# Two-layer cross-attention: scores for the maxima in row strips of the array

### What does this kernel compute?

```python
# layer 0
query = split(q @ Wq.T + bq); key = split(k @ Wk.T + bk); value = split(v @ Wv.T + bv)
score = einsum('bhqd,bhkd->bhqk', query, key) / sqrt(16)
score = where(mask, -inf, score)
o = merge(softmax(score) @ value) @ Wo.T + bo
x = layernorm(residual + o) * gamma + beta
# layer 1, on that x
scores = where(causal, einsum('bhqd,bhkd->bhqk', Q_, K_) / 4, -1e9)
att_h = layernorm(merge(softmax(scores) @ V_) + q) * ln_g + ln_b
return gelu(att_h @ W1.T + b1) @ W2.T + b2 + att_h
```

### What was edited?

The coarse scores of a quarter are now made in two groups `g` of two banks each (`psS`, then `psA`). A group takes heads by strips of 32 rows of the array: strip `2g + b` goes to bank `b`, with one product of 128 columns for each half of the channels, so `kb_hi` holds two heads' keys per strip in 128 columns. The mask is added first, with 64 rows per bank and 256 columns; in layer 0 the upper and the lower 64 rows serve one bank each, for which the mask is also loaded to rows 0 to 63 (that memset goes). VectorE reduces a group of two half-filled banks at once. The first use of `psA` in a tile waits for the low half of the queries. Layer 1's variance product stands behind the fourth quarter's scores of layer 0 instead of ahead of them. Before the first real work, `hold_clock` does 12 idle products instead of 17, and that of the third step writes `psP` and waits for nothing.

```diff
--- before.py
+++ after.py
@@ -64,8 +64,8 @@
 
 
 CCOL, at = {}, 0
-for _n, _w in (("ident", P), ("select", PAIRS * P), ("tile", HC * KEYS),
-               ("head", HC), ("half", 2 * DH), ("causal", KEYS)):
+for _n, _w in (("ident", P), ("select", PAIRS * P), ("tile", 4 * KEYS),
+               ("head", 2), ("half", 2 * DH), ("causal", KEYS)):
     CCOL[_n] = (at, _w)
     at += _w
 NCONST = at
@@ -91,8 +91,8 @@
         for j in range(2):
             sel[2 * p + j, j * KEYS:(j + 1) * KEYS] = 1.0
             sel[MROW:, j * KEYS:(j + 1) * KEYS] = 4.0 * np.eye(KEYS)
-    part("tile")[MROW:] = np.tile(np.eye(KEYS), (1, HC))
-    part("head")[:] = r[:, None] // DH == np.arange(HC)[None]
+    part("tile")[:] = np.tile(np.eye(KEYS), (2, 4))
+    part("head")[:] = r[:, None] // DH % 2 == np.arange(2)[None]
     part("half")[:] = r[:, None] // KEYS == np.arange(2 * DH)[None] // DH
     part("causal")[MROW:] = np.where(np.arange(KEYS)[:, None] > np.arange(KEYS)[None], -BIG, 0.0)
     return c
@@ -190,14 +190,14 @@
         w2_hi, w2_lo = weight("w2", FG, D)
         kt_hi = [sb(f"kt{l}_hi", [P, KC, B, KEYS], F32R) for l in range(2)]
         v2 = [sb(f"v2_{l}", [P, B, D]) for l in range(2)]
-        kb_hi = [sb(f"kb{l}_hi", [P, KC, HC * KEYS], F32R) for l in range(2)]
+        kb_hi = [sb(f"kb{l}_hi", [P, KC, 2 * KEYS], F32R) for l in range(2)]
         ks = [sb(f"ks{l}", [P, PAIRS, P], F32R) for l in range(2)]
         vb = [sb(f"vb{l}", [P, PAIRS, 2 * DH]) for l in range(2)]
         ident = sb("ident", [P, P])
         ones = sb("ones", [P, P], F32R)
-        head, half = sb("head", [P, HC]), sb("half", [P, 2 * DH])
+        head, half = sb("head", [P, 2]), sb("half", [P, 2 * DH])
         select = sb("select", [P, PAIRS, P], F32R)
-        tile_id = sb("tile_id", [P, HC * KEYS], F32R)
+        tile_id = sb("tile_id", [P, 4 * KEYS], F32R)
         vec = sb("vec", [P, NVEC])
         eps = sb("eps", [P, 1])
         wo_mean = sb("wo_mean", [P, KC])
@@ -318,6 +318,10 @@
         def normalised(l, tail):
             return last_n0 if tail and l == 0 else n[l][:]
 
+        def max_bank(g):
+
+            return psS if g == 0 else psA
+
         def w2_bank(ty):
 
             return psA if ty is None else psP
@@ -353,7 +357,8 @@
 
                 wait_alone(sp, sync_passed, (mask_ready, t.count(1, 0)))
                 src = maskT[t.batch(), :, tok] if isinstance(t.i, int) else maskT[bass.ds(t.batch(), 1), :, tok].rearrange("b k s -> (b k) s")
-                sp.dma_start(mask_raw[MROW:, :], src).then_inc(loaded["mask"], 16)
+                for rows in (slice(0, MROW), slice(MROW, P)):
+                    sp.dma_start(mask_raw[rows, :], src).then_inc(loaded["mask"], 16)
 
             def stack_queries(l, t, tx):
 
@@ -535,7 +540,7 @@
                     last.then_inc(kv_ready, 1)
 
             pe.wait_ge(ones_set, 1)
-            hold_clock(psS[:, 0, :], 17)
+            hold_clock(psS[:, 0, :], 12)
             pe.wait_ge(loaded["wk0"], 16)
             pe.wait_ge(loaded["ctx"], 16)
             for m in range(KC):
@@ -591,16 +596,25 @@
                 tok = slice(i * P, (i + 1) * P)
                 masked = l == 0 or (t.half == 0 and i == 0)
                 nm = nm0 if l == 0 else nm1
-                for c in range(KC):
+                for g in range(2):
+                    bank = max_bank(g)
                     if i > 0:
-                        wait(pe, mx_ready[l], t.count(SUB * KC, KC * (i - 1) + c + 1))
-                    last = pe.matmul(psS[:, c, :], q_hi[l][:, c, tok], kb_hi[l][:, c, :], start=True, stop=not masked)
+                        wait(pe, mx_ready[l], t.count(SUB * 2, 2 * (i - 1) + g + 1))
+                    elif g == 1:
+                        wait(pe, q_lo_ready[l], t.count(KC, KC))
                     if masked:
-                        last = pe.matmul(psS[:, c, :], nm[:, tok], tile_id[:], start=False, stop=True)
+                        for b in range(2):
+                            rows = slice(MROW * b, MROW * (b + 1)) if l == 0 else slice(MROW, P)
+                            pe.matmul(bank[:, b, 0:4 * KEYS], nm[rows, tok], tile_id[rows, :], start=True, stop=False)
+                    for c in range(KC):
+                        for b in range(2):
+                            rows = slice(QROW * (2 * g + b), QROW * (2 * g + b + 1))
+                            last = pe.matmul(bank[:, b, 2 * KEYS * c:2 * KEYS * (c + 1)], q_hi[l][rows, c, tok], kb_hi[l][rows, c, :],
+                                             start=not masked, stop=not masked or c == KC - 1)
                     last.then_inc(sn_ready[l], 1)
 
             def turn_max(l, t, tx, ty):
-                wait(pe, mx_ready[l], t.count(SUB * KC, SUB * KC))
+                wait(pe, mx_ready[l], t.count(SUB * 2, SUB * 2))
 
                 if l == 0 and ty is None:
                     pe.wait_ge(kt_lo_ready, KC)
@@ -832,14 +846,13 @@
                 if tx.half == 0:
                     wait(pe, kb_ready[0], KB * tx.batch() + KC)
                 for i in range(SUB):
+                    scores_max(0, tx, i)
                     if i == SUB - 1 and tv is not None:
                         wait(pe, dev_step[0], ty.count(2, 1))
                         wait(pe, sqsum_ready[1], tv.count(1, 1))
                         statistic(psF[:, 1, :], zsum[:], var_ready[1])
-                    scores_max(0, tx, i)
                     if third and i < SUB - 1:
-                        wait(pe, q_lo_ready[0], tx.count(KC, KC))
-                        hold_clock(psA[:, 0, :], 3)
+                        hold_clock(psP[:, 0, :], 3)
                     if first and i == 0:
                         pe.wait_ge(loaded["wv0"], 16)
                         pe.wait_ge(ctx_doubled, 1)
@@ -930,7 +943,7 @@
                                    bias=col(f"bk{l}", m)).then_inc(kt_hi_ready, 1)
 
             keys_hi(0, psF)
-            act.wait_ge(set_up, 3)
+            act.wait_ge(set_up, 2)
 
             def weights_q1():
 
@@ -1127,7 +1140,6 @@
         def _(dve):
 
             dve.memset(eps[:], EPS).then_inc(set_up, 1)
-            dve.memset(mask_raw[0:MROW, :], 0).then_inc(set_up, 1)
             dve.memset(f(nm1[:]), 0.0).then_inc(set_up, 1)
             dve.memset(f(ones[:]), 1.0 / D).then_inc(ones_set, 1)
             for l in range(2):
@@ -1226,10 +1238,11 @@
                     dve.tensor_tensor(c0[:, m, :], psA[:, m, :], c0[:, m, :], ALU.add).then_inc(c0_copied, 1)
 
             def maximum(l, t, i):
-                for c in range(KC):
+                for g in range(2):
                     if t is not None:
-                        wait(dve, sn_ready[l], t.count(SUB * KC, KC * i + c + 1))
-                        dve.tensor_reduce(mx[l][:, i, c * HC:(c + 1) * HC], psS[:, c, :].rearrange("p (h k) -> p h k", k=KEYS),
+                        wait(dve, sn_ready[l], t.count(SUB * 2, 2 * i + g + 1))
+                        dve.tensor_reduce(mx[l][:, i, :].rearrange("p (c r h) -> p r c h", c=KC, h=2)[:, 2 * g:2 * (g + 1)],
+                                          max_bank(g)[:, :, 0:4 * KEYS].rearrange("p b (c h k) -> p b c h k", c=KC, k=KEYS),
                                           AXX, ALU.max).then_inc(mx_ready[l], 1)
 
             def normalise(l, t, cs=range(KC)):
@@ -1402,7 +1415,7 @@
 
             def mask_rows(t):
 
-                wait_alone(pool, gpsimd_passed, (loaded["mask"], t.count(16, 16)), (st_ready[0], t.count(PAIRS, 0)))
+                wait_alone(pool, gpsimd_passed, (loaded["mask"], t.count(32, 32)), (st_ready[0], t.count(PAIRS, 0)))
                 pool.tensor_scalar(nm0[:], mask_raw[:], -BIG, 0.0, ALU.mult, ALU.add).then_inc(mask_ready, 1)
 
             def blocks(l, t):
@@ -1416,9 +1429,9 @@
                 for c in range(KC):
                     src = f(kt_hi[l][:, c]).rearrange("p b s -> p (b s)")
                     src = src[:, b * KEYS:(b + 1) * KEYS] if isinstance(b, int) else src[:, bass.ds(b * KEYS, KEYS)]
-                    pool.tensor_tensor(kb_hi[l][:, c, :].rearrange("p (h s) -> p h s", h=HC),
-                                       src.unsqueeze(1).to_broadcast([P, HC, KEYS]),
-                                       head[:].unsqueeze(2).to_broadcast([P, HC, KEYS]), ALU.mult).then_inc(kb_ready[l], 1)
+                    pool.tensor_tensor(kb_hi[l][:, c, :].rearrange("p (h s) -> p h s", h=2),
+                                       src.unsqueeze(1).to_broadcast([P, 2, KEYS]),
+                                       head[:].unsqueeze(2).to_broadcast([P, 2, KEYS]), ALU.mult).then_inc(kb_ready[l], 1)
 
             def value_blocks(l, b):
                 pool.wait_ge(v2_ready, l + 1)
@@ -1437,7 +1450,7 @@
             pool.wait_ge(loaded["x"], 16)
             rounded(x_hi[:], x_raw[:, 0]).then_inc(x_split, 1)
             constant("tile", tile_id[:])
-            pool.wait_ge(set_up, 3)
+            pool.wait_ge(set_up, 2)
             mask_rows(Tile(0, 0))
```

### What does the profiler show before the change?

One profiled execution on the slowest core, in us unless ns is written; L12 is line 12 of the kernel. 1 busy time (PEld: TensorE's weight loads), 2 busy tenths in 40 slices (PEclk: granted clock), 3 DMA queues, 4 the chain that ended last, 5 costly groups with the idle time before them and its releaser, 6 DMA issues.

```text
span 525.3 us, 7145 instructions
## 1 busy us (share of the span) xinstructions
PE 496.8 (95%) x2318; PEld 337.0 (64%) x2318; DVE 331.2 (63%) x461; ACT 301.6 (57%) x459; POOL 203.8 (39%) x160
## 2 busy tenths in 40 slices
PE   8799698978999999999999999999999999899997
PEld 7556356655767677675767686667676776426776
DVE  4648756486748773887568764977487748834211
ACT  2166251627883687448863887278836884347580
POOL 6207003630563337611843076505633351005462
PEclk9999895989999999999999999999999999959999
DMA  8952614060505350343116240615051500600011
GB/s 259 231 181 52 167 36 103 0 163 0 121 3 125 95 124 15 83 122 83 41 41 158 62 96 0 162 40 120 3 127 49 121 4 0 158 4 0 1 41 40
DMA packets 36511, 42.40 MB, mean 81 GB/s; under 512 B 15634, under 2 KB 19348, under 8 KB 36484
## 3 DMA queue, kind: packets, MB, share of 16 engines
q1 hardware_dynamic: 34788, 41.07, 30.9%
q10 hardware_dynamic: 1696, 1.00, 0.8%
HBM read 11.41 MB, written 5.24 MB: 32 GB/s over the span
## 4 chain that ended last, share of the span: by engine, by line
PE 75%; DVE 6%; POOL 5%; ACT 5%; issue 4%; SPq 3%; DMA 1%; POOLq 0%; DVEq 0%; ACTq 0%
PE psP L468 9%; PE psP L470 8%; PE psP L469 8%; PE psS L630 6%; PE psS L597 5%; PE psA L475 4%; PE psA L477 4%; PE psA L476 4%; PE psF L742 3%; PE psF L646 3%; PE psS L634 3%; PE psP L646 3%; PE psF L649 3%; PE psP L649 2%; SPq L369 2%
## 5 line engine op out<-in xcount | busy, mean ns | idle before, releaser
L1479 POOL TENSOR_TENSOR h_lo<-h_f,h_hi 128x512 fp32r<-128x512 f32 x64 | 86.4, 1365 | 167.8 <-ACT h_hi L976 167.5
L1232 DVE TENSOR_REDUCE mx<-psS 128x8 f32<-128x512 f32 x128 | 82.4, 685 | 23.8 <-PE psS L597 12.9
L995 ACT ACTIVATE probs<-psS 128x512 f32<-128x512 f32 x128 | 70.3, 594 | 44.4 <-PE psS L634 18.3
L597 PE MATMUL psS<-kb_hi,q_hi 128*128 128x512 f32 x128 | 55.9, 471 | 4.0 <-DVE mx L1232 2.0
L630 PE MATMUL psS<-qs,ks 128*128 128x512 f32 x120 | 50.7, 438 | 5.7 <-DMA qs<-q_lo 5.3
L468 PE MATMUL psP<-n_hi,w_hi 128*128 128x512 f32 x128 | 52.4, 409 | 1.1 <-DVE n_lo L1272 0.6
L970 ACT ACTIVATE h_f<-psP,b1f 128x512 f32<-128x512 f32 x64 | 44.0, 687 | 12.9 <-PE psP L470 8.9
L469 PE MATMUL psP<-n_lo,w_hi 128*128 128x512 f32 x128 | 50.2, 392 | 0.0
L470 PE MATMUL psP<-n_hi,w_lo 128*128 128x512 f32 x128 | 50.1, 392 | 0.0
L630 PEld LDWEIGHTS psS<-qs,ks 128*128 128x128 f32 x120 | 23.1, 192 | 28.4 <-issue 12.4
L468 PE MATMUL psP<-h_hi,w_hi 128*128 128x512 f32 x96 | 40.8, 425 | 0.0
(11 more groups left out here) (171 smaller groups left out, 1063.9 us busy)
## 6 DMA issues: line engine op xcount, KB each, us to landing
qs<-q_hi SPq DMA_DIRECT2D x128, 128.0 KB, 2.4
qs<-q_lo SPq DMA_DIRECT2D x64, 128.0 KB, 2.4
x_raw<-in_xT SPq DMA_DIRECT2D x8, 512.0 KB, 4.2
outT<-res SPq DMA_DIRECT2D x16, 256.0 KB, 2.1
raw_w<-in_w1T SPq DMA_DIRECT2D x1, 1024.0 KB, 7.0
raw_w<-in_w2T SPq DMA_DIRECT2D x1, 1024.0 KB, 9.5
ks<-kt_hi_scratch SPq DMA_DIRECT2D x28, 32.0 KB, 2.0
raw_wq<-in_wqT SPq DMA_DIRECT2D x2, 256.0 KB, 4.5
```

The source lines that it names most:

```text
L597: last = pe.matmul(psS[:, c, :], q_hi[l][:, c, tok], kb_hi[l][:, c, :], start=True, stop=not masked)
L995: act.activation(probs[:, p % NPB, :], psS[:, p % 2, :], ACT.Exp, scale=SCALE).then_inc(pr_ready[l], 1)
L1232: dve.tensor_reduce(mx[l][:, i, c * HC:(c + 1) * HC], psS[:, c, :].rearrange("p (h k) -> p h k", k=KEYS), AXX, ALU.max).then_inc(mx_ready[ ...
L1479: pool.tensor_tensor(h_lo[:, g, :], h_f[:, g % NHF, :], f(h_hi[:, g, :]), ALU.subtract).then_inc(h_lo_ready, 1)
```

### How fast was the old version?

| what | value |
|---|---|
| time, median of 3 (lowest, highest) | 525.11 us (523.93, 526.98) |
| the profiled execution's own time | 527.35 us |
| its span in the trace | 525.3 us |
| TensorE (PE) busy | 496.8 us, 95% |
| weight loads (PEld) | 337.0 us, 64% |
| VectorE (DVE) busy | 331.2 us, 63% |
| ScalarE (ACT) busy | 301.6 us, 57% |
| GpSimd (POOL) busy | 203.8 us, 39% |
| mean granted TensorE clock | 0.968 of full speed |
| chain that ended last, shares | PE 75%, DVE 6%, POOL 5%, ACT 5%, issue 4%, SPq 3%, DMA 1% |

### What did the forecast say?

TensorE was taken as the bound: 16 us saved on quarters and about 2 us from key blocks and warm-up, less 2 us and 4 us of waits and less gain in unhidden steps, net about -12 us: 513 us, range 502 to 536.

### Faster or slower?

The kernel now needs 6.2% more time.

The kernel takes 557.07 us after the change (median of 4 runs, 555.66 to 558.96) and 524.52 us before it (median of 4): the ratio is 1.0616, 95% interval 1.0588 to 1.0643. It is 32.5 us slower, where 513 us was forecast.

The account below looks back on a forecast made before the run.

Parts of the forecast that it names:

- TensorE is the bound in the steady steps: Steady steps: TensorE bounds the kernel where the change acts, busy 11.97 of 12 us in one stage, 95% overall.
- products and loads of different strips overlap: Scores for the maxima: the change pays only if products in different row strips overlap, weight loads included; expected, not fully.
- about 0.55 us a quarter in layer 0: Layer 0's scores for the maxima: twelve short products take about 0.55 us a quarter instead of 0.93, saving 0.38.
- The row it went by: Profile row behind the overlap estimate: eight weight loads for different column strips took 0.16 us together; row strips expected alike.
- layer 1's quarter: Layer 1's scores for the maxima: eight short products take about 0.35 us a quarter instead of 0.47, saving 0.12.
- The wait for the last maximum: VectorE's reductions stay at 685 ns, so this wait grows some 0.25 us in layer 1, 2 us in all.
- the new wait for the low half of the queries and other engines: Allowance of another 4 us for the new wait for the low query half and what other engines set.
- The rival: Row-strip loads queue at 0.114 us each: quarters 1.37 and 0.91 us, kernel about 545 us; slower by over 0.5%: 0.24.
- The gain beside the strips: Smaller key blocks and shorter warm-up give about 2 us; layer 0's moved variance product fills the wait for the last maximum.

### Why was the prediction wrong?

The prediction was a gain of 12 us to 513 us; the kernel lost 32.5 us. The main cause: in layer 0 a quarter's scores for the maxima became four bursts of products of alternating height (64 rows for the masks, 32 for the scores), and each burst takes 0.31 us (two products of 256 columns) or 0.37 us (four of 128). The trace shows that no weights are loaded for a burst while the products before it run. The quarter takes 1.36 us plus 0.2 us at its edges, against 0.93 us before. The same twelve products with all masks ahead of all scores take 0.81 us, and that order alone brought the kernel from 557.07 us to 534.83 us: 0.55 us in each of 36 masked quarters (32 of layer 0, four of layer 1), priced at the full clock, make 20 of these 22 us. With all of the change but the strips it took 522.32 us, so the strips cost 35 us; with strips in layer 1 alone it took 533.71 us, so 23 of the 35 us are layer 0's.

- Right: TensorE is the bound in the steady steps, so that what its products lose shows in the time. Between two transposes it was busy in 35.04 of 35.04 us after the change.
- Right: products and loads of different strips overlap. Eight score products in four strips took 0.38 us in layer 1 (0.35 us was forecast), and 0.84 us when the same columns were computed at full height.
- Wrong, and the step that failed: "about 0.55 us a quarter in layer 0". It carried the overlap seen within one kind of product over to a quarter in which two heights alternate. The row it went by was also weak evidence: the eight weight loads in 0.16 us are of 32 columns each, 256 columns together, as many as in two full loads, which at 0.114 us each take 0.23 us one behind the other. Measured are 1.36 us and 0.2 us at the edges, 0.6 us over before where 0.38 us less was expected. Over 32 quarters that is 20 us of loss instead of 12 us of gain, at full clock and before waits absorb a part.
- Mis-sized: layer 1's quarter. Its inside was right, but the edges cost 0.1 us each, so an unmasked one loses 0.12 us instead of gaining as much. The masked first quarter of an even tile was left out: tiles with one lose 1.35 us in layer 1's part, tiles without one 0.46 us.
- Left out: the clock, which the forecast put at nothing without a reason. In the first 30 us the granted clock averaged 0.77 after the change and 1.00 before, and from 60 to 140 us 0.74 and 0.87. The first transposes of maxima came 6.3 us later, and the opening as a whole took 11.9 us longer; how these divide between the dearer quarters and the clock wasn't separated.
- Too large: the waits. The wait for the last maximum was to grow by 2 us; all such waits together were 4.2 us before and 2.5 us after the change. For the new wait for the low half of the queries and other engines 4 us were allowed; ahead of the products for the maxima the profile shows 0.3 us of that wait.
- The rival, weight loads that queue at 0.114 us each and 545 us for the kernel, named the right side, though it was 12 us short. Its 1.37 us for a quarter of layer 0 nearly equals the measured 1.36 us, but by another mechanism: for layer 1 it gave 0.91 us, which four strips did in 0.38 us; and moving the masks ahead, with as many products, saved 22 us. That a number agrees in one layer doesn't confirm the mechanism.
- The gain beside the strips was there. The moved variance product and the shorter warm-up together gave 522.32 us as against 525.17 us for the kernel before in the same comparison; layer 0's part of a step was 0.5 us shorter, since the product fills the wait for the last maximum. The smaller key blocks weren't tried alone.

What isn't settled: how the price of a burst divides between the change of height and the number of strips at work. Moving the masks ahead changed both. That four products alone took 0.37 us even with no change of height between the groups (when the second group waited for VectorE, in the run without layer 0's mask products) suggests that the start and end of a burst are a large part. Nor was it tried what brings the clock down in each of the opening steps.

### What carries over to other kernels?

Where products of small height are needed, group all of one height (here all masks, then all scores) so that all strips work at once, and count the bursts as well as the products. Each burst behind products of another height here cost 0.3 to 0.4 us, and each edge to the full-height work about 0.1 us. Even the better order did not pay: two strip bursts took 1.01 us with their edges, where four full-height products of 0.23 us took 0.93 us, and in layer 1 one burst took 0.58 us in place of 0.47 us. Full-height products of 512 columns that also multiply zeros were the cheaper form in every quarter compared here. Longer bursts of strips were not tried. Where such work stands in the opening of a kernel, read the granted clock there too.

### What did the runs show of the hardware beyond what was expected?

- Four score products in two strips and eight in four strips took the same time, 0.37 and 0.38 us; two mask products of 64 rows took 0.31 us and four took 0.43 us. For the scores two more strips were almost free; for the masks two more products cost 0.12 us.
- A 128-column product at full height took 0.105 us from start to start (eight in 0.84 us), less than half of the 0.23 us of one with 512 columns, but far more than a quarter of it. Twenty-four products of one column, each with a load of 128, took 0.114 us each before the change, so at this width the columns streamed hardly count, and the load of the weights is the likely limit.
- The granted clock depended on what kind of products filled the opening. With twelve idle products ahead, TensorE stood idle for about 1.55 us at 8 us whatever followed. With full-height products behind them the clock stayed at 1.00 in the first 30 us; with strips in both layers, masks and scores alternating, it averaged 0.77, but 0.94 with the masks moved ahead and 0.95 without layer 0's mask products. With seventeen idle products and the alternating strips it stayed at 1.00. So it fell that far only where the short warm-up and the four bursts came together. From 60 to 140 us it averaged 0.73 even with seventeen, 0.74 after the change, 0.78 with the masks moved ahead, 0.87 with short products at full height, 0.88 without strips and 0.90 with strips in layer 1 alone. These are means of one traced execution each.
